# Two attention blocks and two mixtures of experts on one core: reordering the loads and stores ahead of the first batches

## The edit

SyncE: the small constants (identity in f16, row heads, diagonal) are issued ahead of the first batch's keys; the second batch's keys go from ahead of the first query store to behind the load of the first batch's queries; the fourth query store goes ahead of the last nine transfers of the first batch's key stack; the load of the second batch's queries goes ahead of the third batch's keys and the second batch's stack. ScalarE: the load of the first bias tile is issued after the second square, and the first split of the second batch's keys (`high(1, 0)`) after `high_queries(3)`. TensorE: the last turn of the queries stands ahead of the first turn of the second batch's keys. No work is added or left out.

```diff
             sp.dma_start(xin[:, 4:TT, :], x_rows[:, 4:TT, :]).then_inc(x_in[1], 16)
-            load_keys(0, 0)
             for dst, src in early:
                 sp.dma_start(dst, src).then_inc(early_in, 16)
+            load_keys(0, 0)
             for dst, src in gates_of:
                 sp.dma_start(dst, src).then_inc(gates_raw, 16)
-            load_keys(1, 1)
             store_queries(0)
             sp.wait_ge(q_stored[0], 32)
             load_queries(0, 0)
+            load_keys(1, 1)
             store_queries(1)
             stack_keys(sp, 0, 0, range(0, 2))
             store_queries(2)
+            store_queries(3)
             stack_keys(sp, 0, 0, range(2, NG))
-            store_queries(3)
+            load_queries(1, 1)
             load_keys(2, 2)
             sp.wait_ge(q_stored[1], 32 * (NQ - 1))
             stack_keys(sp, 1, 1, range(0, 2))
-            load_queries(1, 1)
             load_keys(3, 3)
             stack_keys(sp, 1, 1, range(2, NG))
 
@@ ScalarE
             root_x(0)
-            load_bias(act, 0)
             high_queries(0)
             square_x(1)
+            load_bias(act, 0)
             act.wait_ge(k_zero, 1)
@@ ScalarE
             load_bias(act, 2)
-            high(1, 0)
             root_x(3)
             act.wait_ge(gates_raw, 32)
             act.activation(gates[:, :], gates_in[:, :], ACT.Tanh).then_inc(gates_done, 1)
             high_queries(3)
+            high(1, 0)
             high(1, 1)
@@ TensorE
             turn_q(2)
+            turn_q(3)
             keys(1, 0)
-            turn_q(3)
```

## The program it belongs to

```python
# x (32, 56, 128), ctx (32, 1500, 128), bias (1, 16, 56, 1500), 16 heads of 8
x = x + tanh(g_xattn[0]) * attention0(layernorm(x), ctx, ctx, bias, w_out)
x = x + tanh(g_ffn[0])   * mixture0(layernorm(x), ...)      # 8 experts, best 2
x = x + tanh(g_xattn[1]) * attention1(layernorm(x), ctx, ctx, scale)
x = x + tanh(g_ffn[1])   * mixture1(layernorm(x), ...)

# attention0
logits  = einsum('bhqd,bhkd->bhqk', q, k) + bias
weights = softmax(logits / sqrt(8))
out     = einsum('bhqk,bhkd->bhqd', weights, v) -> (b, q, 128) @ w_out
```

## Where the time went without the edit

| | |
|---|---|
| time, median of 3 runs | 1144.69 us (1140.53 to 1146.36) |
| profiled execution: its time, its span | 1145.49 us, 1143.7 us |
| busy share of the span: TensorE matmul, VectorE, ScalarE, GpSimd | 95%, 69%, 68%, 57% |
| chain that ended last: TensorE, SyncE's queue, DMA | 89%, 3%, 1% |

### One profiled run, no edit

One profiled execution on the slowest core, in us unless ns is written; L12 is line 12 of the kernel. 1 busy time (PEld: TensorE's weight loads), 2 busy tenths in 40 slices (PEclk: granted clock), 3 DMA queues, 4 the chain that ended last, 5 costly groups with the idle time before them and its releaser, 6 DMA issues.

```text
span 1143.7 us, 33972 instructions
## 1 busy us (share of the span) xinstructions
PE 1085.7 (95%) x13334; PEld 886.7 (78%) x13334; DVE 787.8 (69%) x2169; ACT 782.6 (68%) x1417; POOL 651.0 (57%) x635
## 2 busy tenths in 40 slices
PE   4579999999999999999999999999899999899997
PEld 3479989989899899899998998784678878445554
DVE  6547777777777777777777776736666663688886
ACT  5447767767677777776776766544455653899997
POOL 3578888888888888888888887617411100000000
PEclk9989999999999999999999999989999998999999
DMA  8754454444544445345345343249189990000000
GB/s 216 216 169 131 137 146 119 132 146 123 130 141 134 121 138 146 115 133 158 107 132 161 104 130 120 65 137 185 56 191 233 217 173 1 1 1 9 9 1 17
DMA packets 162079, 137.28 MB, mean 120 GB/s; under 512 B 35920, under 2 KB 137712, under 8 KB 161920
## 3 DMA queue, kind: packets, MB, share of 16 engines
q1 hardware_dynamic: 160912, 129.73, 43.6%
q10 hardware_dynamic: 1008, 5.38, 1.5%
HBM read 68.98 MB, written 8.03 MB: 67 GB/s over the span
## 4 chain that ended last, share of the span: by engine, by line
PE 89%; SPq 3%; DVE 2%; ACT 2%; DMA 1%; issue 1%; POOL 1%; DVEq 0%; ACTq 0%
PE ps_t L1694 25%; PE ps_o L1709 14%; PE ps_s L1684 14%; PE ps_s L1001 4%; PE ps_o L974 4%; PE ps_m L1652 3%; PE ps_m L1013 3%; PE ps_o L1013 3%; PE ps_t L755 3%; PE ps_s L933 3%; PE ps_t L955 2%; PE ps_m L1727 2%; SPq L379 2%; PE ps_t L1001 1%; PE ps_o L1718 1%
## 5 line engine op out<-in xcount | busy, mean ns | idle before, releaser
L1550 DVE CUSTOM_DVE_ANT_0 sc<-ps_s,bias_sb 128x500 f32<-128x500 f32 x672 | 442.0, 674 | 195.6 <-PE ps_s L1684 191.5
L1425 ACT ACTIVATE ptT<-ps_t 125x512 f32<-125x512 f32 x672 | 380.7, 611 | 199.8 <-PE ps_t L1694 191.7
L1694 PEld LDWEIGHTS ps_t<-id_sb,sc 128*125 128x125 f32 x2688 | 401.9, 189 | 23.5 <-issue 0.6
L1291 POOL TENSOR_SCALAR sc<-sc,negmax 128x1500 f32<-128x1500 f32 x224 | 339.7, 1516 | 122.1 <-DVE negmax L1558 118.4
L1694 PE MATMUL ps_t<-id_sb,sc 128*125 128x128 f32 x2688 | 405.6, 273 | 0.0
L1684 PE MATMUL ps_s<-kst,qbd 120*128 120x500 f16 x672 | 257.6, 385 | 14.7 <-POOL qbd L1274 8.8
L1709 PE MATMUL ps_o<-ptT,vp 125*32 125x112 f32 x6144 | 174.2, 262 | 0.4 <-issue 0.4
L1709 PEld LDWEIGHTS ps_o<-ptT,vp 125*32 125x32 f32 x6144 | 143.8, 110 | 15.7 <-issue 0.8
L1274 POOL TENSOR_TENSOR qbd<-qs,window_sb 120x280 f16<-120x280 f16 x160 | 100.6, 655 | 7.0 <-DMA qs<-q_hl 7.0
L1116 DVE TENSOR_TENSOR kst<-kst 128x448 f16<-128x448 f32 x128 | 77.6, 622 | 31.4 <-ACT kst L1094 30.7
L1684 PEld LDWEIGHTS ps_s<-kst,qbd 120*128 120x128 f16 x672 | 67.3, 100 | 40.4 <-POOL qbd L1274 15.9
(11 more groups left out here) (225 smaller groups left out, 1475.5 us busy)
## 6 DMA issues: line engine op xcount, KB each, us to landing
kst<-kT SPq DMA_DIRECT2D x240, 118.1 KB
kst<-hl SPq DMA_DIRECT2D x240, 118.1 KB
kv<-in_ctx_dram SPq DMA_DIRECT2D x24, 672.0 KB
kvx<-in_ctx_dram SPq DMA_DIRECT2D x12, 672.0 KB
kst<-in_ctx_dram SPq DMA_DIRECT2D x12, 672.0 KB
k_kept<-kT SPq DMA_DIRECT2D x8, 756.0 KB, 5.2
ptT<-k_kept SPq DMA_DIRECT2D x8, 756.0 KB, 8.5
normed<-in_ctx_dram SPq DMA_DIRECT2D x8, 672.0 KB
```

The lines of the kernel that those rows point to most:

```text
L1291: pool.tensor_scalar(sc[:, s, :], sc[:, s, :], negmax[:, s:s + 1], 1.0, ALU.add, ALU.mult).then_inc(shifted, 1)
L1425: act.activation(turned(t, q), ps_t[0:KP, q, :].rearrange("p (c r) -> p c r", r=P), ACT.Exp).then_inc(probs, 1)
L1550: dve.tensor_tensor_reduce(out=sc[:, s, KT * j:KT * (j + 1)], in0=ps_s[:, j, 0:KT], in1=bias_sb[:, t, KT * j:KT * (j + 1)], scale=SCALE0, ...
L1694: last = pe.transpose(ps_t[0:KP, q, P * c:P * (c + 1)], sc[:, slot(n), KP * cc:KP * (cc + 1)], id_sb[:, :])
```

## On the chip

The kernel needs nearly the same time, 0.42% more.

The changed kernel takes 1148.80 us (median; 1144.31 to 1151.49) against 1143.78 us (1140.53 to 1146.36) of the kernel before, run beside it: ratio 1.0042, 95% interval 1.0030 to 1.0053, 5.0 us longer. Its profiled execution took 1148.5 us, with a span of 1146.7 us.

A forecast was written before the change was run, and what follows sets the result against it. The prediction took TensorE to bound the unchanged steady state, so only the ramp counted: +2.5 - 2.5 us, about nothing, with 0.5 us left as a gain. It forecast 1144 us, range 1138 to 1149.5.

The forecast's parts named there:

- the store's wait ends sooner and that does not reach the end: ScalarE's ramp wait for the fourth query store: ends about 7 us sooner, near 35 us instead of 41.94, without reaching the end.
- the next gate: Split of the third batch's keys, at 45.98 us before; it needs the load issued at 38.73 us.
- the bias loads as competitors: Two bias loads that ScalarE issues behind the released wait compete on DMA engines 0.82 busy; no size of their own.
- the sum of that gate: Later split and shorter GpSimd stretch to the second batch's queries: +2.5 - 2.5, about nothing, with 0.5 us left as gain.
- The delay: Third batch's keys: query loads likely 3 us, second batch's keys one more; split near 48 to 49 us, 2 to 3 later.
- The shrinking: GpSimd, split to second batch's queries: fourth tile's subtraction already done (1.5 to 2 us), 0.74 us query wait gone.
- that the ramp's loss is the whole loss: From about 67 us TensorE hardly waits, so what the ramp saves or loses passes to the end almost in full.
- The stated rival: Third batch's keys land as early as now, nearly all 7 us kept, about 1138 us; faster by over 0.5% got 0.23.

## Looking back

### Why the prediction was wrong

**The main cause.** The change frees ScalarE about 6 us sooner, and with it two bias loads of 750 KB, which had been issued behind the third batch's keys and are now issued ahead of them. The DMA engines are nearly full there (0.94 busy between 42 and 48 us, when the keys are under way), so the keys come later: their split on ScalarE starts at 50.79 us in the mean of four traces of the new order, at 46.67 us in four of the old (the kernels themselves and three variants of each that differ from them only later). With these two loads put behind the split, and all else of the change kept, the split started at 45.30 us and the kernel took 1143.22 us, 5.6 us less than the changed kernel's 1148.80. With the keys issued ahead of six small query loads again instead, their split still started at 49.83 us and the time stayed at 1147.38. The Trainium skill has the rule for it, in "DMA: Bandwidth & Descriptors", section "Queues, rings and completion order": each DMA engine takes turns between the queues that have work for it, packet by packet. By that rule a load on ScalarE's queue slows one on SyncE's also when the latter was issued first, and the traces agree: from the keys' first issue to their split it took 9.0 us in the changed kernel and 12.8 us with the keys issued ahead of the query loads and of both bias loads, 5.9 us with the bias loads held back.

**Right: the store's wait ends sooner and that does not reach the end.** The prediction put the end of ScalarE's wait for the query stores near 35 us instead of 41.94; it came at 35.66. It named the next gate, the third batch's keys, and the bias loads as competitors, and both were what the runs showed.

**Wrong: the sum of that gate.** This is the step that failed. The prediction put the split 2 to 3 us later and let the stretch from there to the end of the second batch's queries on GpSimd shrink by 2.5 us, about nothing in sum. Measured in four traces of either order, the split came 4.1 us later, and from there to TensorE's first scores of the second batch, which follow those queries, it took 15.09 us instead of 16.85, 1.8 us less. The sum is a loss of 2.4 us, and some 2 us are left at 83 us.

The delay was worked out from issue times, 3 us for six query loads and 1 us for the second batch's keys, and put at 2 to 3; the two bias loads were named but got no term of their own. In the first pair of traces the keys were issued only 1.8 us later (40.57 us against 38.73), and their split came 3.6 us later. The bias loads are the missing term: with them held back the split came 4.3 us sooner than in the changed kernel (45.30 us against 49.60).

The shrinking was sized without the clock. While ScalarE waits for the keys, TensorE stands still for 8.00 us, and between 48 and 54 us its granted clock was 0.50, the 1.2 GHz level, where it had been 1.00 in the kernel before. GpSimd waited 1.95 us for the fifth tile's maximum, against 0.57 us before. Some 0.8 us of that is the clock, an estimate: from TensorE's start to the end of that tile's last scores it took 1.01 and 0.63 us, and the same two steps took 0.44 and 0.38 us at the higher level. The Trainium skill says in "TensorE: Matmul & The Clock Gate", Part 1, that "the default state is throttled, and activity releases the throttle". This trace agrees: behind the 8.00 us of standing still a matmul of 500 columns took 0.62 us, and 0.38 us from 55.21 us on, when TensorE had been at work again.

**Wrong in part: that the ramp's loss is the whole loss.** The prediction took it that what the ramp, the first 70 us or so, saves or loses passes to the end almost in full. Up to 746 us that holds: from the copy of the second batch's values at 83 us to the sum near 746 us it took 662.65 to 662.81 us in eight traces of both orders. Behind it, it does not. With both orders cut ahead of the last products with the values, the new one was 1.91 us longer (761.00 against 759.09); cut behind the first attention, 2.55 us (768.52 against 765.97); whole, 5.0 us. Each of the first two is uncertain by some 2 us. By the medians the other 2.5 us arise in the mixtures and the second attention, which the change does not touch, but no trace shows them there: from the sum near 746 us to the end, the kernel before took 397.7 us and the changed one 400.1, and with a little work added ahead of it the old order took 398.0 and the new one 395.8.

What the traces do show is that the same work behind the steady state is not of one length. From that sum to the next one it took 10.6 us in four traces and 12.0 to 12.1 us in four others, with old and new orders among both. Two runs asked whether a small shift of the work decides this: 1.31 us of added work in the steady state cost the kernel before 3.9 us (2.1 us or more by its interval), and 2.19 us of it cost the changed kernel 0.8 us, with an interval some 2 us to either side that leaves out neither 0 nor 2.19. The first speaks for it, the second decides nothing, and which stage loses the 2.5 us in the typical execution stays open.

**The stated rival.** The strongest way to the other side was that the keys land as early as now, for about 1138 us. With the bias loads behind the split they did (45.30 us). The one execution of it that was traced, the fastest of ten, kept the gain: it stood 4.2 us ahead of the kernel before at 83 us and took 1137.92 us. But the median was 1143.22, no faster than the kernel before. Whether the other executions gained less in the ramp or lost it again behind the steady state is not shown.

### What to carry to other kernels

Before an engine's wait is shortened, read what it issues next: a transfer that the wait held back goes out sooner too, and on full DMA engines it takes its share from whatever is needed first, here on another queue. Put transfers that are needed late behind the use of those that are needed soon, on the engine that issues them; reordering the other queue did not help here. And size a change of a few microseconds from several traces: one pair stood 0.45 us apart where four pairs gave 2.1 us, and even those four left some 2.5 us to either side.

### What the runs showed of the hardware

- The issue of a load on SyncE is not of one price: the two transfers of one batch's keys took 5.49 us to issue in the changed kernel, with the DMA engines 0.94 busy between 42 and 48 us, and 1.39 us at 68 us in the same trace, with the DMA engines 0.32 busy between 68 and 70 us.
- A shift made in the first 70 us passed unchanged through 660 us of steady state (from the copy near 83 us to the sum near 746 us it took 662.65 to 662.81 us in eight traces: the kernel before, the changed one, the keys ahead, the bias loads behind the split, and both cut pairs). Then it changed by over 3 us within 25 us: with the keys ahead of the query loads the trace was 1.48 us behind that of the kernel before at 746 us, and 1.76 us ahead of it where the norm's scaling reads the last of ps_m (769.48 against 771.24 us), with a granted clock of 1.00 against 0.73 between 760 and 770 us.
- The recorded clock did not show every slow stretch. In the kernel before it is 1.00 from 40 to 50 us, but the same 500-column matmul took 0.62 us at 43.89, 45.16 and 46.43 us, as at the recorded lower level, and 0.38 us from 49.24 us on. The duration of a known matmul is the better witness there.
- From one sum of GpSimd to the next near the end of the first attention it took either 10.6 us (granted clock 0.95 to 1.00 between 745 and 760 us) or 12.0 to 12.1 us (0.89), in four traces each, for the same work.
